# First attention: the softmax sums of the second chunk, added up on GpSimd instead of multiplied on TensorE

## The chip, the cores and the metric

The kernel runs on one core of a Trainium2 chip. A core has TensorE (matrix products into PSUM), VectorE, ScalarE and GpSimd (elementwise work; GpSimd reads and writes SBUF only) and DMA queues; each engine works through its own instructions in the order in which they are written, and semaphores hold one back until another has got far enough. The metric is the device time of one execution in microseconds.

## The reference

A block of two parts on 4 sequences of 1024 tokens with 128 channels. The first part is a causal attention with 16 heads whose keys and values come from a latent of 32 channels; the second a transformer block with its own causal attention (16 heads of 8 channels) and a mixture of experts. The change is in the softmax of the first attention:

```python
latent_bll = jnp.einsum('bld,dc->blc', x_bld, Wkv_down)
k_blhd = jnp.einsum('blc,chk->blhk', latent_bll, Wk_up)
v_blhd = jnp.einsum('blc,chk->blhk', latent_bll, Wv_up)
attn = jnp.einsum('bqhd,bkhd->bhqk', q_blhd, k_blhd) / jnp.sqrt(HD)
mask = jnp.arange(l)[None, :] <= jnp.arange(l)[:, None]
attn = jax.nn.softmax(jnp.where(mask, attn, neg_inf), axis=-1)
y_blhd = jnp.einsum('bhqk,bkhd->bqhd', attn, v_blhd)
return jnp.einsum('bqhd,hdo->bqo', y_blhd, Wout)
```

## The kernel before

Heads go in groups of four; 16 groups (4 sequences of 4 groups) make the first attention, 16 more the second. A group has two chunks of 512 queries. A chunk goes over blocks of 128 keys: four for the first chunk, eight for the second, of which the last four lie on the diagonal and have 512, 384, 256 and 128 columns left. A chunk's key block (all four heads) is called a quad here, twelve to a group.

For each quad TensorE multiplies keys by queries into a bank of `score_ps` (L1106), ScalarE takes the exponential into `probs` (L914), GpSimd zeroes what lies behind the diagonal (L699, diagonal blocks only), and TensorE multiplies by the latent rows into `value_ps` (L1123) and, in the first attention, by ones into `sum_ps`, the third bank of `score_ps` (L1132). Both add up over the key blocks. The four heads take 32 rows of PSUM each. `probs` holds three quads (`PROBS`), so the exponentials of a quad wait for `quad_done` of the third quad before.

At a chunk's end ScalarE copies sums and values out (`drain`, L875), TensorE transposes the sums (`flip`, L1142), VectorE takes their reciprocals, GpSimd widens them (L703), TensorE transposes back (`spread`, L1150) and VectorE multiplies. There is one `value_ps`: the next chunk's values wait for the drain.

Beside that, the row maxima of the next group are found: TensorE multiplies scores into `tile_ps` (L1087), of which there are two, and VectorE takes masked maxima (L1462), 24 tiles to a group. In the first groups of a sequence the middle steps of the sequence before are dealt in between: the projection, two layer norms (statistics, Newton steps L1366 to L1370, application L1359, an addition), the products of the second attention's queries, keys and values, and the rotation (VectorE L1517 to L1528, GpSimd L684 and L687).

The order of all of this is made by a planner (`Plan`) that runs when the kernel is built: it keeps a time for each engine, prices each step, takes the step that TensorE can start first, by rank where several can, and writes the steps in one list. Each engine's program takes its own from that list, in that order. A change of prices or steps therefore deals the whole order anew.

## Time and profile before

| | us |
|---|---|
| median of three runs | 1809.9 (1807.98 to 1811.64) |
| the profiled execution | 1810.96 |
| its span | 1809.2 |

The profile gives for each instruction its engine, line, tiles, start and length, and what ended the idle time before it. Matmuls are pipelined with modelled ends, so that two that follow each other overlap on the page; the distance from start to start is what one costs. A matmul of two f32 operands leaves two records per head. TensorE's clock is given as a share of 2.4 GHz, and 0.50 is 1.2 GHz. A busy engine need not be the one that is waited for: a stretch is to be read from what ends last in it.

### The profile page before, as it was taken

How to read it: one execution, taken by the hardware profiler on the slowest of the kernel's cores; microseconds unless marked ns; L12 is line 12 of the kernel's file. 1: busy time of each engine (PE TensorE's matmuls, PEld its weight loads, DVE VectorE, ACT ScalarE, POOL GpSimd, SP SyncE). 2: the span in 40 equal slices, each digit the busy share in tenths (PEclk: the TensorE clock that was granted, in tenths of full speed). 3: DMA queues.
4: the chain of work that ended last, by engine and by line, in shares of the span. 5: the costliest groups of instructions: out<-in, count | busy, mean ns of one | idle time of the engine just before them, and what ended most of it. 6: DMA issues, size and time to landing. Idle time of an engine off the chain costs nothing. (4 is left out here: it accounts for less than half of the span.)

```text
span 1809.2 us, 28224 instructions
## 1 busy us (share of the span) xinstructions
PE 1561.8 (86%) x9809; PEld 900.5 (50%) x9809; DVE 1170.5 (65%) x3512; ACT 817.9 (45%) x1857; POOL 358.2 (20%) x469
## 2 busy tenths in 40 slices
PE   4789999999999999999999998999999999439930
PEld 3444554545454445555455555554555554328820
DVE  3674666758568566776667878787878873413326
ACT  1125455354435445354554654565544637013312
POOL 1001111012111211013220131122114104035532
PEclk9769999999999999999998998899988989569975
DMA  3311111112112021210111124011101000014441
GB/s 82 70 36 33 31 37 34 25 36 82 36 37 48 2 83 36 48 37 33 53 24 31 35 107 166 19 31 31 26 15 49 20 2 13 21 39 125 118 106 47
DMA packets 69416, 86.18 MB, mean 48 GB/s; under 512 B 12955, under 2 KB 54954, under 8 KB 68761
## 3 DMA queue, kind: packets, MB, share of 16 engines
q1 hardware_dynamic: 65176, 79.07, 16.6%
q0 software_dynamic: 4096, 5.30, 0.9%
q8 instruction: 78, 1.28, 0.3%
q14 instruction: 66, 0.53, 0.1%
HBM read 31.72 MB, written 29.43 MB: 34 GB/s over the span
## 5 line engine op out<-in xcount | busy, mean ns | idle before, releaser
L1462 DVE CUSTOM_DVE_ANT_0 tile_ps<-tile_ps,late_key 128x128 f32<-128x128 f32 (+7 forms) x1024 | 757.5, 782 | 307.2 <-PE tile_ps L1087 302.5
L914 ACT ACTIVATE probs<-score_ps 128x512 f32<-128x512 f32 (+3 forms) x1536 | 671.6, 494 | 613.8 <-PE score_ps L1106 602.5
L699 POOL TENSOR_SCALAR_AFFINE_SELECT probs<-probs 128x512 f32<-128x512 f32 x256 | 166.2, 650 | 976.5 <-ACT probs L914 976.2
L1106 PE MATMUL score_ps<-stack,latent 98*128 98x512 f32 (+2 forms) x768 | 268.5, 403 | 23.9 <-ACT probs L914 17.1
L1087 PE MATMUL tile_ps<-stack,q_all 96*128 96x512 f32 (+2 forms) x768 | 241.8, 406 | 19.2 <-DVE max_of L1462 18.0
L1087 PE MATMUL tile_ps<-latent,stack 96*128 96x512 f32 (+2 forms) x768 | 231.4, 394 | 13.9 <-DVE max_of L1462 9.2
L1106 PE MATMUL score_ps<-q_all,stack 104*128 104x512 f32 (+2 forms) x768 | 233.7, 389 | 2.4 <-ACT probs L914 2.1
L1087 PEld LDWEIGHTS tile_ps<-stack,q_all 96*128 96x128 f32 x768 | 134.2, 206 | 138.5 <-DVE max_of L1462 92.3
L1106 PEld LDWEIGHTS score_ps<-stack,latent 98*128 98x128 f32 x768 | 136.6, 189 | 133.4 <-ACT probs L914 68.5
L1087 PEld LDWEIGHTS tile_ps<-latent,stack 96*128 96x128 f32 x768 | 125.5, 198 | 119.6 <-DVE max_of L1462 89.2
L1106 PEld LDWEIGHTS score_ps<-q_all,stack 104*128 104x128 f32 x768 | 138.7, 200 | 78.3 <-ACT probs L914 56.0
L1123 PE MATMUL value_ps<-probs,latent_rows 128*32 128x512 f32 (+3 forms) x1536 | 164.5, 500 | 3.0 <-ACT attended L875 0.8
L1123 PE MATMUL value_ps<-probs,x_rows 128*9 128x512 f32 (+3 forms) x1536 | 161.8, 493 | 2.9 <-POOL probs L699 1.9
L1132 PE MATMUL score_ps<-probs,ones 128*32 128x512 f32 (+3 forms) x1536 | 159.1, 486 | 0.0
L1462 DVE DVE_READ_ACCUMULATOR2_ANT max_of<- 128x1 f32 x1024 | 145.9, 142 | 0.0
L1132 PEld LDWEIGHTS score_ps<-probs,ones 128*32 128x32 f32 x1536 | 49.4, 110 | 76.0 <-issue 70.5
L720 POOL DMA_INDIRECT token_out<-expert_out,out_at x64 | 62.5, 977 | 78.4 <-DVE expert_out L1716 60.5
L668 POOL DMA_INDIRECT slots_in<-late x64 | 62.9, 982 | 66.0 <-issue 66.0
L976 ACT ACTIVATE hidden<-score_ps,b 128x512 f32<-128x512 f32 x64 | 43.5, 687 | 66.2 <-PE score_ps L1280 66.0
L703 POOL COPY wide_inv<-turn_inv 128x512 f32<-128x512 f32 x32 | 20.5, 640 | 261.2 <-DVE turn_inv L1484 261.2
L1290 PE MATMUL tile_ps<-w,hidden 128*128 128x128 f32 x512 | 59.6, 275 | 0.0
L1280 PE MATMUL score_ps<-expert_in_t,w_parts 128*128 128x512 f32 x192 | 54.3, 419 | 6.0 <-DVE expert_in_t L1699 2.7
(164 smaller groups left out, 1214.7 us busy)
## 6 DMA issues: line engine op xcount, KB each, us to landing
stack<-q_high SPq DMA_DIRECT2D x128, 128.0 KB
stack<-q_low SPq DMA_DIRECT2D x64, 128.0 KB
q_all<-q_scratch SPq DMA_DIRECT2D x48, 128.0 KB
stack<-k_scratch SPq DMA_DIRECT2D x192, 32.0 KB
expert_in<-slots_in SPq DMA_DIRECT2D x8, 516.0 KB, 5.7
q_scratch<-products SPq DMA_DIRECT2D x8, 512.0 KB, 3.1
slots_in<-attended SPq DMA_DIRECT2D x2, 2048.0 KB, 10.7
token_out<-attended SPq DMA_DIRECT2D x2, 2048.0 KB, 18.6
```

Of the source, the lines that this page charges most:

```text
L668: pool.indirect_dma_start(out=slots_in, out_offset=bass.IndirectOffsetOnAxis(ap=put_at[:, k, m:m + 1], axis=0), in_=h2_rows[:, m, :], in_o ...
L699: pool.affine_select(out=part, in_=part, compare_op=ALU.is_ge, fill=0.0, base=0, pattern=[[0, GROUP], [1, P]], channel_multiplier=-1).then ...
L720: pool.indirect_dma_start(out=token_out, out_offset=bass.IndirectOffsetOnAxis(ap=out_at[:, e, m:m + 1], axis=0), in_=expert_out[:, e % 2, ...
L914: act.activation(probs[:, GROUP * (quad % PROBS) + h, off:], score_ps[:, s.bank, off:], ACT.Exp, scale=KDIM ** -0.5 if s.g < FIRST2 else H ...
L976: act.activation(hidden[:, c, f, :], score_ps[:, unit % 2, :], ACT.Gelu, bias=b1[:, e, f:f + 1]).then_inc(hid_done, 1)
L1087: last = pe.matmul(tile[:, col:col + wide], queries_of(s.g, h, STACK, slice(P * qb, P * (qb + 1))), keys_of(s.g, h, STACK, slice(k0, k0 + ...
L1106: pe.matmul(bank_at(s)[:, start:], keys_of(s.g, h, ROWS2, slice(P * kb, P * (kb + 1))), queries_of(s.g, h, ROWS2, slice(BANK * c + start, ...
L1123: last = pe.matmul(value_ps[LATENT * h:LATENT * h + (LATENT if s.g < FIRST2 else HD2 + 1), off:], v, probs[:, GROUP * (quad % PROBS) + h, ...
L1132: last = pe.matmul(sum_ps[LATENT * h:LATENT * (h + 1), off:], ones[:, 0:LATENT], probs[:, GROUP * ((QUADS * s.g + s.what) % PROBS) + h, off:],
L1280: mm = pe.matmul(score_ps[:, unit % 2, :], w1_parts[:, e % 2, low_w, P * f:P * (f + 1)], expert_in_t[:, e % 2, low_x, BANK * c:BANK * (c + ...
L1290: last = pe.matmul(tile_ps[:, 1, BANK * c + P * m:BANK * c + P * (m + 1)], hidden[:, c, f, P * m:P * (m + 1)], w2[:, e % 2, f, :], start=f ...
L1462: ins = dve.tensor_tensor_reduce(row, row, late_key[:, SEQ - keys:], 1.0, MASKED, ALU.add, ALU.max, max_of[:, h, qb:qb + 1])
```

## The change

In the second chunk of the first attention's groups the sums by key block are gone. GpSimd adds up the probabilities in a new SBUF tile `total` (128 x 4 x 512): for the second to fourth key block head by head, right behind each exponential (`add_head`; the first of them adds the first two blocks), for the four diagonal blocks all heads in one instruction behind their mask (`add_masked`). When all are in, TensorE multiplies ones by `total` (`sums_of_total`, four heads of 512 columns), and that is the chunk's sum. `quad_done` of these quads is counted after the values; the exponentials that reuse a place in `probs` wait for the adds of its former quad as well, the drain of the second chunk waits for `summed`, and the first add of a group waits for the former group's product. The planner has the adds on GpSimd, at prices of its own, a step `total`, and two more rules on when values and flips may come. The first chunk and the second attention are as they were.

The core of the diff:

```diff
-        slot = self.used[n - PROBS] if n >= PROBS else 0.0
+        slot = max(self.used[n - PROBS], self.added.get(n - PROBS, 0.0)) if n >= PROBS else 0.0
...
+        if is_added(g, q) and 0 < kb < CB:
+            self.pool = max(self.pool, done) + 1060
...
+                if is_added(g, q):
+                    self.pool += GROUP * (BANK - off) * 2.04 + 100
...
-        if g < FIRST2:
+        if g < FIRST2 and not is_added(g, q):
             done = self.on_pe(2 * (BANK - off) * 0.885, 0, True)
             self.add("sums", g, q)
...
-        if kb == CB * (c + 1) - 1:
+        if kb == CB * (c + 1) - 1 and is_added(g, q):
+            self.special.append((self.added[self.value - 1], "total", g, None))
+        elif kb == CB * (c + 1) - 1:
             self.drains.append((done, g, c))
...
+        total = sb("total", [P, GROUP, BANK], F32, both)
...
+                if s.kind == "score" and is_added(s.g, s.what[0]) and 0 < QUAD_LIST[s.what[0]][1] < CB:
+                    add_head(s)
...
+                        n_masked += 1
+                        if is_added(s.g, s.what[0]):
+                            add_masked(s, n_masked)
...
                     act.wait_ge(quad_done, quad - PROBS + 1)
+                    if is_added(*divmod(quad - PROBS, QUADS)):
+                        act.wait_ge(added, adds_before(*divmod(quad - PROBS, QUADS), GROUP - 1))
...
+                if c and g < FIRST2:
+                    act.wait_ge(summed, g + 1)
...
-                if s.g >= FIRST2:
+                if s.g >= FIRST2 or is_added(s.g, s.what):
                     last.then_inc(quad_done, 1)
...
+                elif s.kind == "total":
+                    sums_of_total(s)
```

The new functions that it calls on GpSimd and TensorE:

```python
def add_head(s):
    q, h = s.what
    _, kb, _ = QUAD_LIST[q]
    at = GROUP * ((QUADS * s.g + q) % PROBS) + h
    first = GROUP * ((QUADS * s.g + q - 1) % PROBS) + h
    if kb == 1:
        if h == 0 and s.g:
            pool.wait_ge(summed, s.g)
        other = probs[:, first, :]
    else:
        pool.wait_ge(added, adds_before(s.g, q - 1, h))
        other = total[:, h, :]
    pool.sem_inc(mask_turn, 1)
    pool.wait_ge(probs_ready, s.unit + 1)
    pool.tensor_tensor(total[:, h, :], probs[:, at, :], other, ALU.add).then_inc(added, 1)

def add_masked(s, masks):
    q, _ = s.what
    _, kb, off = QUAD_LIST[q]
    at = GROUP * ((QUADS * s.g + q) % PROBS)
    pool.wait_ge(added, adds_before(s.g, q - 1, GROUP - 1))
    pool.sem_inc(mask_turn, 1)
    pool.wait_ge(masked, masks)
    part = total[:, :, off:]
    pool.tensor_tensor(part, part, probs[:, at:at + GROUP, off:], ALU.add).then_inc(added, 1)

def sums_of_total(s):
    pe.wait_ge(added, ADDS * (s.g + 1))
    for h in range(GROUP):
        last = pe.matmul(sum_ps[LATENT * h:LATENT * (h + 1), :], ones[:, 0:LATENT], total[:, h, :],
                         start=True, stop=True, skip_group_check=True)
    last.then_inc(summed, 1)
```

GpSimd's program in plain groups (groups 0 to 2), before: the select of each diagonal block, of both chunks, and the widening copies.

```order
L699 AFFINE_SELECT probs<-probs 128x4x128 x6
L703 COPY wide_inv<-turn_inv 128x512
L699 AFFINE_SELECT probs<-probs 128x4x128 x3
L703 COPY wide_inv<-turn_inv 128x512
L699 AFFINE_SELECT probs<-probs 128x4x128 x5
```

The second chunk of such a group after the change:

```order
L732 TENSOR_TENSOR total<-probs 128x512 x4
L732 TENSOR_TENSOR total<-probs,total 128x512 x4
L764 COPY wide_inv<-turn_inv 128x512
L732 TENSOR_TENSOR total<-probs,total 128x512 x2
L764 COPY wide_inv<-turn_inv 128x512
L732 TENSOR_TENSOR total<-probs,total 128x512 x2
L757 AFFINE_SELECT probs<-probs 128x4x128
L743 TENSOR_TENSOR total<-total,probs 128x2048
L757 AFFINE_SELECT probs<-probs 128x4x128
L743 TENSOR_TENSOR total<-total,probs 128x4x384
L757 AFFINE_SELECT probs<-probs 128x4x128
```

Twelve adds by head and four adds of all heads now stand between the selects, and the widening copies stand between the adds.

TensorE's program at the end of group 2, before: from the fifth key block's values of the second chunk to the seventh's (`latent_rows` are the values, `ones` the sums, `tile_ps<-latent,stack` the maxima of the next group but one).

```order
L1123 MATMUL value_ps<-probs,latent_rows 32x512 x4
L1132 MATMUL score_ps<-probs,ones 32x512 x4
L1106 MATMUL score_ps<-stack,latent 128x256 x2
L1094 MATMUL tile_ps<-ident,max_parts 128x128
L1150 MATMUL tile_ps<-ident,wide_inv 128x128 x4
L1106 MATMUL score_ps<-stack,latent 128x256
L1123 MATMUL value_ps<-probs,latent_rows 32x384 x4
L1132 MATMUL score_ps<-probs,ones 32x384 x4
L1106 MATMUL score_ps<-stack,latent 128x256 x5
L1087 MATMUL tile_ps<-latent,stack 128x256 x4
L1106 MATMUL score_ps<-stack,latent 128x512 x2
L1123 MATMUL value_ps<-probs,latent_rows 32x256 x4
```

After the change, from the fifth key block's values to the sixth's, and from the last key block's to the total's product:

```order
L1188 MATMUL value_ps<-probs,latent_rows 32x512 x4
L1171 MATMUL score_ps<-stack,latent 128x384
L1171 MATMUL score_ps<-stack,latent 128x256 x8
L1152 MATMUL tile_ps<-latent,stack 128x256 x4
L1188 MATMUL value_ps<-probs,latent_rows 32x384 x4
```

```order
L1188 MATMUL value_ps<-probs,latent_rows 32x128 x4
L1171 MATMUL score_ps<-stack,latent 128x384
L1152 MATMUL tile_ps<-latent,stack 128x512
L1152 MATMUL tile_ps<-latent,stack 128x256
L1171 MATMUL score_ps<-stack,latent 128x384
L1205 MATMUL score_ps<-total,ones 32x512 x4
```

The values of the diagonal blocks stand later against the scores than before: all scores of the group come ahead of the sixth key block's values, and scores and maxima of the next groups ahead of the total's product.

## Rows read from the trace of the kernel before

**Rows 1.** The page, busy time by engine, and VectorE's costliest group.

```profile
PE 1561.8 (86%) x9809; PEld 900.5 (50%) x9809; DVE 1170.5 (65%) x3512; ACT 817.9 (45%) x1857; POOL 358.2 (20%) x469
...
L1462 DVE CUSTOM_DVE_ANT_0 tile_ps<-tile_ps,late_key 128x128 f32<-128x128 f32 (+7 forms) x1024 | 757.5, 782 | 307.2 <-PE tile_ps L1087 302.5
```

**Rows 2.** Windows: stretch, length, each engine's busy us (instructions), clock, DMA share, GB/s.

```profile
100.00:922.00 822.00, 779.05 (x5263) 409.71 (x5262) 543.16 (x1481) 397.65 (x913) 123.24 (x182) 0.99 0.16 40
922.00:1542.00 620.00, 582.49 (x3463) 335.89 (x3462) 467.29 (x1494) 346.93 (x828) 141.20 (x190) 0.93 0.13 42
207.50:253.10 45.60, 44.51 (x310) 23.08 (x309) 29.07 (x75) 23.33 (x53) 6.19 (x11) 1.00 0.17 37
244.40:256.10 11.70, 11.15 (x97) 6.12 (x98) 4.99 (x23) 5.99 (x16) 3.10 (x5) 1.00 0.02 5
...
330.00:358.10 28.10, 26.40 (x202) 12.26 (x201) 22.66 (x97) 13.61 (x30) 3.18 (x5) 1.00 0.07 21
```

**Rows 3.** Timeline of TensorE, group 2: start us, length, line, tiles, count.

```profile
221.97 0.64 PE L1123 MATMUL value_ps<-probs,latent_rows 128*32 128x256 f32 x8
222.43 0.61 PE L1132 MATMUL score_ps<-probs,ones 128*32 128x256 f32 x8
...
224.34 0.43 PE L1123 MATMUL value_ps<-probs,latent_rows 128*32 128x128 f32 x8
224.58 0.40 PE L1132 MATMUL score_ps<-probs,ones 128*32 128x128 f32 x8
...
226.32 1.06 PE L1123 MATMUL value_ps<-probs,latent_rows 128*32 128x512 f32 x8
227.21 1.04 PE L1132 MATMUL score_ps<-probs,ones 128*32 128x512 f32 x8
228.18 0.62 PE L1087 MATMUL tile_ps<-latent,stack 96*128 96x512 f32 x2
...
248.88 0.85 PE L1123 MATMUL value_ps<-probs,latent_rows 128*32 128x384 f32 x8
249.55 0.83 PE L1132 MATMUL score_ps<-probs,ones 128*32 128x384 f32 x8
```

**Rows 4.** Timeline of GpSimd: rotary products, a diagonal select, a last addition.

```profile
244.46 0.63 POOL L699 TENSOR_SCALAR_AFFINE_SELECT probs<-probs 128x512 f32<-128x512 f32 x1 [22.60 <-ACT probs L914]
...
416.47 2.05 POOL L684 TENSOR_TENSOR products<-qk,rope 128x512 f32<-128x512 f32 x2
...
1765.64 2.34 POOL L729 TENSOR_TENSOR x_rows<-x_back,xn 128x1024 f32<-128x1024 f32 x1 [20.44 <-ACT xn L983]
```

**Rows 5.** Timeline of ScalarE, group 2: second key block's exponentials, and the drain.

```profile
226.13 1.12 ACT L914 ACTIVATE probs<-score_ps 128x512 f32<-128x512 f32 x2
...
256.14 0.60 ACT L875 ACTIVATE sum_inv<-score_ps 128x512 f32<-128x512 f32 x1
```

**Rows 6.** Timelines: VectorE and GpSimd instructions that overlap, and one block that doesn't.

```profile
426.14 1.23 DVE L1520 TENSOR_TENSOR qk<-qk,rope 128x1024 f32<-128x1024 f32 x1
426.32 1.54 POOL L699 TENSOR_SCALAR_AFFINE_SELECT probs<-probs 128x512 f32<-128x512 f32 x1 [0.86 <-ACT probs L914]
427.27 1.10 DVE L1462 CUSTOM_DVE_ANT_0 tile_ps<-tile_ps,late_key 128x896 f32<-128x896 f32 x1
...
1752.42 4.41 DVE L1723 SCALAR_TENSOR_TENSOR xn<-fetched,gate_of,xn 128x128 f32<-128x128 f32 x16 [17.90 <-DMA fetched<-token_out]
...
1762.15 6.50 DVE L1723 SCALAR_TENSOR_TENSOR xn<-fetched,gate_of,xn 128x128 f32<-128x128 f32 x16
```

**Rows 7.** Windows: the first, shortest and last stretch at 0.50, and one before.

```profile
965.70:976.00 10.30, 9.46 (x24) 6.78 (x25) 8.04 (x28) 3.72 (x8) 0.63 (x1) 0.50 0.12 31
...
1453.80:1457.20 3.40, 3.40 (x13) 0.98 (x11) 1.59 (x5) 1.71 (x4) 0.00 (x0) 0.51 0.02 5
...
1470.80:1474.30 3.50, 1.23 (x6) 0.85 (x6) 3.26 (x15) 0.00 (x0) 0.00 (x0) 1.00 0.00 0
1474.30:1488.00 13.70, 12.90 (x43) 10.40 (x43) 9.29 (x43) 2.91 (x6) 0.63 (x1) 0.50 0.01 2
```

More of the change, by code:

```diff
@@ L290, in do_special @@
             self.special.append((self.pool + 60, "spread", g, what))
+        elif kind == "total":
+            done = self.on_pe(2 * BANK * 0.885, ready, True)
+            self.add("total", g, None)
+            self.drains.append((done, g, 1))
         elif kind == "spread":
@@ L334, in choices @@
                     self.drain()
-                held = bool(self.drains)
+                held = bool(self.drains) or any(kind == "total" for _, kind, _, _ in self.special)
                 ready = max(ready, self.chunk_at)
@@ L339, in choices @@
         for k, (ready, kind, g, what) in enumerate(self.special):
+            if kind == "flip" and any(other == "spread" for _, other, _, _ in self.special):
+                continue
             if kind == "turn" and g % GROUPS == 0 and g > FIRST2 and what == 0:
```

23 lines of the change are left out of this document (19 added, 4 removed).

## The prediction

> **What bounds the kernel now.** I read the page's busy times first, then the stages, one group of the first attention in order of time, and last what the other engines wait for. TensorE is busy 86% of the whole span, and VectorE, the next, 65%; VectorE's largest group, the running maximum, spent 307.2 us idle, of which 302.5 ended with a matmul of TensorE [rows 1]. The first attention runs from 100 to 922 us, with TensorE busy for 779.05 of 822 us at a granted clock of 0.99; the second, from 922 to 1542, has 582.49 of 620 at 0.93 [rows 2]. One plain group (207.5 to 253.1, no middle steps in it) takes 45.6 us, with TensorE busy 44.51, VectorE 29.07, ScalarE 23.33 and GpSimd 6.19 [rows 2]. So TensorE sets the pace of the stage that is changed, at its upper clock of 2.4 GHz, and GpSimd is nearly empty there: cutting TensorE's work is worth something, up to the point where GpSimd's chain becomes the later one. The chain of waits is of no help, as it covers the last stretch alone.
>
> **What is removed.** TensorE's price of a product is the distance from its start to the start of the next one. With 512 columns, values start at 226.32, their sums at 227.21 and the next matmul at 228.18: 0.89 us for four heads, and about 0.08 more for the change back to other shapes. The narrower ones are 0.67 (384 columns), 0.46 (256) and 0.24 (128), by the same distances [rows 3]. A group loses the sums of the second chunk, 5 x 0.89 + 0.67 + 0.46 + 0.24 = 5.82 us, and gains one product of 512 columns, 0.97: 4.85 us less, 77.6 us over 16 groups. That is the most that the change can give, if TensorE stays the bound throughout.
>
> **What is added on GpSimd.** Per group 12 adds of 128x512 and four adds over all heads of 2048, 1536, 1024 and 512 elements. The nearest rows are GpSimd's products of the rotary step, two of 512 elements in 2.05 us, and the last additions, 1024 elements in 2.34 us [rows 4]. The first gives 1.025 us for a head's add: 12.3 us. For the 5120 masked elements the two give 10.25 and 11.7 us; I take 10.5, since the second waited for VectorE at its start (below). With four selects of 0.63 us [rows 4] and some 0.3 us of waits for its own results, the chain is 12.3 + 10.5 + 2.5 + 0.3 = 25.6 us. Now the exponentials of the second key block start at 226.13 and the drain is at 256.14 [rows 5], 30.0 us, so by its length alone the chain fits.
>
> It doesn't fit where it stands. From the select of the fifth key block (244.46, [rows 4]) to the drain (256.14) are 11.7 us. Afterwards the same stretch is GpSimd's: 2.5 + 10.5 + 0.3 = 13.3, then the product with the total, 0.97, and about 0.3 until the drain starts: 14.6 us, 2.9 more. Each mask stands behind the add before it in GpSimd's queue, so the values of the later key blocks wait too, and TensorE's product with the total waits for the last add with the next group's maxima and scores queued behind it, and ScalarE's drain waits for that product with the next group's exponentials behind it. Ahead of that stretch lie 37.0 us (207.5 to 244.46), in which four sums go: 3.6 us less. Net -0.7 us a group; a further -0.6 I allow for the next group's scores, which can run during the chain's last two links, as three key blocks of probabilities have room. So **-1.3 us a group, -21 us in all**. Its ends: -77.6, and +2.9 x 16 = +46, if what goes ahead of the stretch is held by VectorE instead (the 24 maxima stand there, and two widening copies in GpSimd's order between the head adds, which wait for VectorE).
>
> **What the adds do to VectorE.** A block of 16 VectorE instructions with two SBUF inputs takes 4.41 us alone and 6.50 with one GpSimd addition of 2.34 us in it [rows 6]: 2.09 us more, so one of them stood still for nearly all of that addition. The other way round, a select of 0.63 us took 1.54 when a VectorE product of 1.23 us with two SBUF inputs was already running [rows 6]. The maxima read PSUM and one SBUF tile, and the maximum of 1.10 us that ran right behind that product, beside the same select, shows no such wait. In the first group of each batch after the first (4, 8 and 12, counted from 0) the norms stand in the second chunk, beside the adds: 17 Newton steps, 8 applications, one addition and two parts. GpSimd then has 16 instructions, 8 head adds and the masked chain, 8 x 1.025 + 13.3 = 21.5 us, during nearly all of which such a VectorE instruction waits. VectorE was busy for 22.66 of 28.10 us in that chunk [rows 2], so at most some 5 us of wait are hidden, less what the maxima that moved out leave. I take 6 us for such a group, and 2 for the three rotations two groups on, which also push GpSimd back by 0.9 each: **+8 a batch, three batches, +24 us**. Ends: 0 (all of it in VectorE's slack) and 3 x (21.5 + 2.7) = +73.
>
> The Trainium skill has this as a rule: Advanced Engine Details and Errata, VectorE Performance Modes, Mode Summary, notes that the second Vector port to SBUF is shared with GpSimd, so that its instructions and VectorE's two-port ones block each other. By that rule the trace agrees, with 6.50 against 4.41 us; without the term the sum would be 1807.
>
> **What the gaps do to the clock.** In the first attention the clock stays at 2.4 GHz. In the second there are nine stretches at 0.50, that is 1.2 GHz, of 3.4 to 13.7 us; the rows show the first, the shortest and the last, and the last came after TensorE had been busy for 1.23 of 3.50 us [rows 7]. In the new end of a group TensorE has what it did from 244.4 to 256.1 (11.15 of 11.70 us busy, [rows 2]) less 1.3 us (2.26 of sums gone, 0.97 of the total added), and that spread over 14.6 us: 67% where it was 95%. In the three batches' first groups it will be less. So I expect the lower clock in about half of the 16 groups, and put 2.3 us on each: half of a stretch of some 9 us lies where TensorE is last again, and half of that is lost. **+18 us.** Ends: 0 and 16 x 4.9 = +79 (every group, all of such a stretch TensorE's).
>
> **What is only moved.** The planner deals the order anew in the second attention too, whose work is the same. I put that at 0, and its ends at one stretch of lower clock more or fewer, 7 us either way.
>
> **The sum.** -21 + 24 + 18 = +21 us. The profiled execution took 1810.96 us (span 1809.2), 1.06 above the median of 1809.9; on that execution the sum gives 1832, on the median **1831**.
>
> **The rivals.**
> - TensorE stays the bound: GpSimd's chain stays under cover, its adds fall into VectorE's slack, and the clock holds. Then -21 us or more: 1789, and 1732 if all 77.6 come. For it: GpSimd has 39 us of 45.6 free, and a chain of 25.6 under 30.0. Against it: the end of the group, 14.6 against 11.7, and the order, which puts all maxima ahead of it. 0.25.
> - The gains and the new waits cancel, each near its middle, to within 0.2%, which is about what a measurement of this kernel can tell from no change: 1810. 0.10.
> - The clock falls in each group and VectorE's waits come near their upper half: -21 + 45 + 60 = +84, 1894. For it: the stretch repeats in all groups. Against it: in the middle groups TensorE has projections and transposes to fill with. 0.12.
> - GpSimd is slower at the masked adds than at the rows I took, at 2.34 us for 1024 or more: +1.2 us a group, all of it in the stretch that ends last, +19, 1850. 0.10. The Trainium skill's rule on this side is GPSIMD Engine Reference, 3.1 and 4.1: elementwise work belongs on VectorE, with 4497 ns for an addition of 2048 elements on GpSimd. By that figure, as an estimate, the 5120 elements cost 11.2 us and the sum would be 1843; the 2.05 us for 1024 here lie lower.
>
> **How the numbers follow.** The forecast (slower by up to about 60 us, through both waits) has 0.43, and with the two slower rivals the chance of slower is 0.65; same 0.10; faster 0.25. The range reaches from the upper end of the first rival, 1788, to 1880, between the forecast and the third: below it lies about 0.10, above it about 0.10.
>
> **What would show it.** The line of the sums falls to a third, 512 records, and the total's line has 128: that part is safe. Right: a group of the plain kind takes 44 to 47 us, GpSimd is busy without a gap from the second key block to the total, TensorE's idle time there ends with GpSimd, VectorE's small steps with two SBUF inputs take several times as long beside the adds as elsewhere, and the first attention has stretches at 0.50. Wrong: a group takes 41 us or less, TensorE's idle time stays near 5%, or the clock stays at 1.00 throughout the first attention.

## The result: 8.8% slower, and the profile after

| | before | after |
|---|---|---|
| median, us | 1810.57 (1807.98 to 1811.64) | 1969.65 (1966.84 to 1974.7) |
| ratio, 95% interval | | 1.0877 [1.0852, 1.0901] |
| span of the profiled execution, us | 1809.2 | 1967.1 |

The change made the kernel slower, as forecast, but by 159 us where the forecast was 21, and outside the range. The page of after, busy time by engine and TensorE's granted clock in 40 slices of the span (tenths), to be set beside [rows 1]:

```profile
PE 1601.4 (81%) x8913; PEld 920.6 (47%) x8913; DVE 1269.6 (65%) x3512; ACT 826.1 (42%) x1857; POOL 780.4 (40%) x725
...
PEclk9578787979888798887988989989898998859975
```

Windows of after (the columns of [rows 2]): the two attentions, then group 3, from the drain before it to that of its first chunk, and on to that of its second:

```profile
100.00:1078.00 978.00, 820.34 (x4383) 431.04 (x4382) 650.26 (x1502) 407.35 (x917) 549.09 (x442) 0.85 0.14 34
1078.00:1698.00 620.00, 580.04 (x3447) 332.97 (x3445) 460.75 (x1474) 344.90 (x823) 131.42 (x181) 0.92 0.13 41
...
289.77:313.55 23.78, 19.75 (x123) 10.72 (x123) 20.50 (x35) 10.07 (x22) 11.40 (x12) 1.00 0.00 1
313.55:347.40 33.85, 30.72 (x132) 14.84 (x132) 10.64 (x38) 13.79 (x30) 21.43 (x16) 0.66 0.22 48
```

The first attention ends at 1078 instead of 922 us: nearly all of the loss lies there, and the second is as long as it was, to 1 us. TensorE has fewer instructions (4383 against 5263) and is busy for longer, 820 against 779 us, as its mean clock fell from 0.99 to 0.85: with two levels, 1.00 and 0.50, that is 0.30 of 978 us, some 290 us, at 1.2 GHz. VectorE is busy with the same work for 650 us instead of 543. GpSimd rose from 123 to 549 and isn't full.

The same group in the kernel before:

```profile
256.14:270.77 14.63, 14.31 (x105) 8.00 (x105) 11.03 (x28) 6.99 (x19) 3.10 (x5) 1.00 0.34 74
270.77:301.79 31.02, 30.24 (x206) 15.06 (x206) 18.05 (x47) 16.33 (x36) 3.10 (x5) 1.00 0.09 19
```

VectorE's work, mostly the next group's maxima, was spread over both chunks; after, two thirds of it stand in the first, where VectorE is busy for 20.50 of 23.78 us. The second has 10.64 us of it left, and TensorE's mean clock there is 0.66. TensorE's products for the maxima alone (stretch, length, busy us with count, clock, DMA share, GB/s), before and after:

```profile
256.14:270.77 14.63, 4.58 (x17) 1.00 0.34 74
270.77:301.79 31.02, 8.98 (x33) 1.00 0.09 19
```

```profile
289.77:313.55 23.78, 8.73 (x30) 1.00 0.00 1
313.55:347.40 33.85, 7.65 (x19) 0.66 0.22 48
```

Of the 19 that are left in the second chunk after the change, none starts before 332.55: its first 19 us have no maxima to fill with. The groups 4, 8 and 12, with the norms, take 78.2 to 79.2 us instead of 56.4.

GpSimd's groups in the first attention of after, each form apart (line, tiles, count, busy us, mean ns of one, idle before it and what ended that):

```profile
L732 POOL TENSOR_TENSOR total<-probs,total 128x512 f32<-128x512 f32 x128 | 159.1, 1274 | 64.4 <-ACT probs L977 64.4
L732 POOL TENSOR_TENSOR total<-probs 128x512 f32<-128x512 f32 x64 | 86.0, 1371 | 70.2 <-ACT probs L977 70.0
...
L743 POOL TENSOR_TENSOR total<-total,probs 128x2048 f32<-128x2048 f32 x16 | 72.6, 4535 | 1.3
L743 POOL TENSOR_TENSOR total<-total,probs 128x1536 f32<-128x1536 f32 x16 | 55.2, 3449 | 1.3
L743 POOL TENSOR_TENSOR total<-total,probs 128x1024 f32<-128x1024 f32 x16 | 37.8, 2360 | 1.3
L743 POOL TENSOR_TENSOR total<-total,probs 128x512 f32<-128x512 f32 x16 | 20.3, 1269 | 1.3
```

Beside [rows 4]: a head's add takes 1.27 to 1.28 us, and the four of a masked chain 4.54 + 3.45 + 2.36 + 1.27 = 11.6. The 1371 ns of the first adds is a mean of two kinds: 58 of the 64 take 1.26 to 1.29 us, and six take 2.2 to 2.3 us, two beside each rotation of VectorE (L1598 and L1602). A group's adds are (159.1 + 86.0) / 16 + 11.6 = 26.9 us, not 22.8.

VectorE's steps in the norms of one sequence, each time over some groups from drain to drain (365 to 560 us before, 425.6 to 671 after; the same columns). Before:

```profile
L1359 DVE TENSOR_SCALAR xn<-xn,mean_var,rstd 128x128 f32<-128x128 f32 x8 | 2.5, 378 | 0.0
...
L1368 DVE SCALAR_TENSOR_TENSOR newton<-newton,var_eps 128x8 f32<-128x8 f32 x6 | 1.0, 167 | 0.2
L1370 DVE SCALAR_TENSOR_TENSOR rstd<-newton,rstd 128x8 f32<-128x8 f32 x6 | 1.0, 165 | 0.1
```

After, the same lines beside the adds:

```profile
L1433 DVE TENSOR_SCALAR xn<-xn,mean_var,rstd 128x128 f32<-128x128 f32 x8 | 9.6, 1268 | 0.0
L1444 DVE SCALAR_TENSOR_TENSOR rstd<-newton,rstd 128x8 f32<-128x8 f32 x9 | 7.3, 809 | 0.2
...
L1442 DVE SCALAR_TENSOR_TENSOR newton<-newton,var_eps 128x8 f32<-128x8 f32 x9 | 3.6, 395 | 0.2
```

They take 2.4 to 4.9 times as long; that such steps would wait beside GpSimd is what [rows 6] let expect. The maxima, which read PSUM, don't: 779 ns on average in the first attention, against 782 before. What the small steps hold up is seen in the timeline of after at a first chunk's end (start us, length, engine, line, tiles, what ended the idle time):

```profile
253.57 4.92 POOL L732 TENSOR_TENSOR total<-probs,total 128x512 f32<-128x512 f32 x4
253.69 4.84 DVE L1544 TENSOR_SCALAR max_parts<-max_of 128x32 fp32r<-128x32 f32 x1
...
258.68 1.22 DVE L1522 CAST q_high<-tile_ps 128x1024 fp32r<-128x1024 f32 x1
259.93 1.22 DVE L1525 TENSOR_TENSOR q_low<-tile_ps,q_high 128x1024 fp32r<-128x1024 f32 x1
261.07 0.25 DVE L1558 RECIPROCAL turn_inv<-tile_ps 128x16 f32<-128x16 f32 x1
...
261.30 0.45 PE L1159 MATMUL tile_ps<-ident,max_parts 128*128 128x128 f32 x1 [6.43 <-DVE q_low L1525]
...
261.69 0.60 ACT L936 ACTIVATE sum_inv<-score_ps 128x512 f32<-128x512 f32 x1 [8.64 <-DVE turn_inv L1558]
...
262.82 1.08 PE L1188 MATMUL value_ps<-probs,latent_rows 128*32 128x512 f32 x4 [1.08 <-ACT attended L936]
```

A step of 0.18 us, the parts (VectorE splits the row maxima into a high and a low half), lasts 4.84 us: it ends at 258.53, when a run of four adds ends (258.49), not when the first of them does. Behind it in VectorE's queue stand the queries' halves and the reciprocals; ScalarE's drain waits 8.64 us for these, TensorE 6.43 us, and then the second chunk's values for the drain.

### The profile page after: what moved, and what is told of

It reads as the page before. It is cut to its first block and busy times, and to the rows that moved or that the text cites. A ratio compares the mean times of both kernels' runs of the same rounds, so it can differ in the third digit from the quotient of the medians.

```text
span 1967.1 us, 26944 instructions
## 1 busy us (share of the span) xinstructions
PE 1601.4 (81%) x8913; PEld 920.6 (47%) x8913; DVE 1269.6 (65%) x3512; ACT 826.1 (42%) x1857; POOL 780.4 (40%) x725
## 5 line engine op out<-in xcount | busy, mean ns | idle before, releaser
L1171 PE MATMUL score_ps<-stack,latent 98*128 98x512 f32 (+2 forms) x768 | 301.3, 438 | 36.7 <-ACT probs L977 33.4
L1152 PE MATMUL tile_ps<-latent,stack 96*128 96x512 f32 (+2 forms) x768 | 260.6, 438 | 63.3 <-DVE max_of L1536 51.7
L1171 PEld LDWEIGHTS score_ps<-stack,latent 98*128 98x128 f32 x768 | 148.8, 207 | 197.4 <-ACT probs L977 142.9
L1152 PEld LDWEIGHTS tile_ps<-latent,stack 96*128 96x128 f32 x768 | 146.4, 227 | 181.5 <-DVE max_of L1536 129.7
L1188 PE MATMUL value_ps<-probs,latent_rows 128*32 128x512 f32 (+3 forms) x1536 | 187.4, 565 | 16.3 <-POOL probs L757 12.3
L743 POOL TENSOR_TENSOR total<-total,probs 128x2048 f32<-128x2048 f32 (+1 forms) x64 | 185.8, 2903 | 5.3
L732 POOL TENSOR_TENSOR total<-probs,total 128x512 f32<-128x512 f32 x128 | 159.1, 1274 | 64.4 <-ACT probs L977 64.4
L732 POOL TENSOR_TENSOR total<-probs 128x512 f32<-128x512 f32 x64 | 86.0, 1371 | 70.2 <-ACT probs L977 70.0
L1041 ACT ACTIVATE hidden<-score_ps,b 128x512 f32<-128x512 f32 x64 | 43.5, 688 | 67.6 <-PE score_ps L1354 67.4
L936 ACT ACTIVATE sum_inv<-score_ps 128x512 f32<-128x512 f32 x32 | 19.1, 598 | 119.7 <-PE score_ps L1197 58.8
L1188 PEld LDWEIGHTS value_ps<-probs,latent_rows 128*32 128x32 f32 x1536 | 32.1, 115 | 66.2 <-issue 31.9
```

What stands on the lines that cost most here:

```text
L732: pool.tensor_tensor(total[:, h, :], probs[:, at, :], other, ALU.add).then_inc(added, 1)
L743: pool.tensor_tensor(part, part, probs[:, at:at + GROUP, off:], ALU.add).then_inc(added, 1)
L1041: act.activation(hidden[:, c, f, :], score_ps[:, unit % 2, :], ACT.Gelu, bias=b1[:, e, f:f + 1]).then_inc(hid_done, 1)
L1152: last = pe.matmul(tile[:, col:col + wide], queries_of(s.g, h, STACK, slice(P * qb, P * (qb + 1))), keys_of(s.g, h, STACK, slice(k0, k0 + ...
L1171: pe.matmul(bank_at(s)[:, start:], keys_of(s.g, h, ROWS2, slice(P * kb, P * (kb + 1))), queries_of(s.g, h, ROWS2, slice(BANK * c + start, ...
L1188: last = pe.matmul(value_ps[LATENT * h:LATENT * h + (LATENT if s.g < FIRST2 else HD2 + 1), off:], v, probs[:, GROUP * (quad % PROBS) + h, ...
```

## The experiments

Each expectation has a theory and a rival, written ahead of the run. Line numbers differ from kernel to kernel. "End" is the start of the last drain of the first attention in the profiled execution: 922.0 us before, 1077.8 after. Ratios are to the kernel before on the same chip.

### Order and adds, taken apart

The kernel after differs from before in three things: the sums are gone, the adds are there, and the steps stand in a new order. Adds of four columns nearly take the second away; the old order (that of the kernel before), with the new work put into it, takes the third away. First the new order with small adds:

```diff
-pool.tensor_tensor(total[:, h, :], probs[:, at, :], other, ALU.add)
+pool.tensor_tensor(total[:, h, 0:4], probs[:, at, 0:4], other[:, 0:4], ALU.add)
...
-part = total[:, :, off:]
+part = total[:, :, off:off + 4]
```

> The changed kernel with each of GpSimd's adds cut to 4 columns a head (the total is then not the sum, so that the output is not the reference's); order, waits and TensorE's work are as in the changed kernel. Theory (GpSimd's adds hold up VectorE and lengthen the group's end; the order itself is sound): 1740 to 1800 us, VectorE's parts at 0.18 us again, at most 3 stretches at 0.50 in the first attention. Rival (the new order of TensorE's and ScalarE's steps is at fault): 1880 us or more.

Measured: 1844.26 us, 1.0188 [1.0157, 1.0219], end 946.1. It lies between the two: nearly without adds the new order is still slower than the kernel before. TensorE's mean clock in the first attention is 0.92, by the two levels some 135 us at 1.2 GHz, where the theory had at most 3 stretches.

Then the old order, with full adds (the change's functions and waits are put in; the product with the total stands where the last sums stood):

```diff
...
 elif s.kind == "sums":
-    sums(s)
+    if not is_added(s.g, s.what):
+        sums(s)
+    elif s.what == QUADS - 1:
+        sums_of_total(s)
```

> The computation of the kernel after (16 adds on GpSimd, one product with the total) in the order of steps that the planner dealt to the kernel before; the product stands where the sums of the last key block stood. The new prices and the new dealing are thereby taken out, the work is that of the change. Theory, the new order carries a part of the loss: with sums and adds both present the new order took 1954 and the old one 1896, 58 us apart, so 1890 to 1930 here. Rival, the loss is the work itself (GpSimd's adds and the waits for them), whatever the order: 1950 to 1985.

Measured: 1887.57 us, 1.0401 [1.0374, 1.0429], end 998.1. That is 2.4 us under the theory's range and 62 under the rival's: the order carries a part of the loss, as the theory had it.

And the old order with small adds:

> The same, with each add cut to four columns a head (the sums are then no longer those of the reference): TensorE's relief in the old order, with next to no work on GpSimd. Theory, the old order would let the relief through: 1735 to 1790, under the kernel before. Rival, an emptier TensorE gives the relief back at the lower clock and at the group's end, as in the new order with small adds (1844): 1810 to 1860.

Measured: 1755.49 us, 0.9671 [0.9642, 0.9701], end 864.4. The theory held.

| end of the first attention, us | small adds | full adds | the adds |
|---|---|---|---|
| old order | 864.4 | 998.1 | +133.7 |
| new order | 946.1 | 1077.8 | +131.7 |
| the order | +81.7 | +79.7 | |

The two add up: from 922.0, the sums' removal gives 57.6 us (adds of four columns included), the adds cost 134, the order 80. The first attention with small adds in the old order and in the new one, then with full adds in the old order (windows, one execution of each kernel):

```profile
100.00:864.40 764.40, 717.70 (x4367) 385.00 (x4367) 546.20 (x1484) 399.11 (x912) 179.48 (x439) 0.97 0.18 43
```

```profile
100.00:946.10 846.10, 776.31 (x4382) 410.30 (x4382) 552.88 (x1502) 407.51 (x916) 178.36 (x442) 0.92 0.16 39
```

```profile
100.00:998.10 898.10, 786.61 (x4362) 416.23 (x4363) 597.07 (x1478) 400.92 (x912) 551.34 (x440) 0.87 0.15 37
```

In the old order the instructions are the same, and the adds make VectorE busy for 51 us more. TensorE's time tells how the 133.7 us come about: it is busy for 68.9 us more with the same instructions, at a mean clock of 0.87 instead of 0.97, and idle for 64.8 us more (111.5 instead of 46.7). In the new order the adds split otherwise, 44.0 us busy and 87.9 idle. The order's price with small adds is 58.6 us busy, at 0.92 instead of 0.97, and 23.1 idle.

What TensorE waits for in the first attention of the old order, small adds first, then full ones (groups of lines):

```profile
L1212 PE MATMUL tile_ps<-ident,wide_inv 128*128 128x128 f32 x124 | 18.8, 273 | 2.5 <-DVE max_of L1527 2.5
...
L1149 PE MATMUL tile_ps<-ident,max_parts 128*128 128x128 f32 x17 | 5.3, 314 | 2.2 <-DVE max_parts L1538 1.3 <-DVE max_of L1527 0.7
```

```profile
L1210 PE MATMUL tile_ps<-ident,wide_inv 128*128 128x128 f32 x124 | 22.7, 313 | 26.3 <-POOL wide_inv L752 24.0 <-DVE max_of L1525 2.3
...
L1147 PE MATMUL tile_ps<-ident,max_parts 128*128 128x128 f32 x17 | 6.0, 352 | 24.9 <-DVE max_parts L1536 21.6 <-DVE attended L1552 2.5 <-DVE max_of L1525 0.7
```

Two waits make up most of the 64.8 us: that for the widening copy behind the adds in GpSimd's queue (24.0 us, none before), and that for the parts on VectorE (21.6 instead of 1.3). In the new order TensorE hardly waits for the copy (1.0 us). GpSimd at the end of group 3 with full adds, old order (timeline):

```profile
297.80 0.66 POOL L745 TENSOR_SCALAR_AFFINE_SELECT probs<-probs 128x512 f32<-128x512 f32 x1
298.54 4.57 POOL L731 TENSOR_TENSOR total<-total,probs 128x2048 f32<-128x2048 f32 x1
303.05 0.61 POOL L752 COPY wide_inv<-turn_inv 128x512 f32<-128x512 f32 x1
303.62 0.64 POOL L745 TENSOR_SCALAR_AFFINE_SELECT probs<-probs 128x512 f32<-128x512 f32 x1
304.34 3.44 POOL L731 TENSOR_TENSOR total<-total,probs 128x1536 f32<-128x1536 f32 x1
...
311.49 1.27 POOL L731 TENSOR_TENSOR total<-total,probs 128x512 f32<-128x512 f32 x1
```

The copy's source was there at 299.5; it starts when the 4.57 us add is over, and TensorE's transposition after it. From the first mask (297.80) to the drain (315.29) are 17.5 us, against 11.7 before and 14.6 in the forecast. TensorE's product with the total takes 1.9 of them, at a mean clock of 0.71 in that stretch, instead of 0.97.

### TensorE's sums put back as unused work

The adds stay and TensorE does the old sums as well. First in the old order, where nobody waits for the total:

```diff
...
+if s.kind == "score" and is_added(s.g, s.what[0]) and 0 < QUAD_LIST[s.what[0]][1] < CB:
+    add_head(s)
...
+    if is_added(s.g, s.what[0]):
+        add_masked(s, n_masked)
```

> The kernel before, its order and all its sums on TensorE kept, with GpSimd's 16 adds a group beside them; nothing uses the total, and only the reuse of a place in probs waits for the adds. Theory (the adds alone cost most of it, by VectorE's waits and GpSimd's slower chain): 1880 to 1950 us, that is over 70 us more than the kernel before. Rival (the cost comes with the product at the chunk's end and the new order): 1810 to 1840 us.

Measured: 1896.35 us, 1.0454 [1.0435, 1.0473], end 1006.4. The theory held: adds whose total nobody uses cost 84 us, by what runs beside them and by what stands behind them (masks, widening copies, and the exponentials that reuse a place in `probs`).

In the new order:

```diff
...
+if is_added(s.g, s.what):
+    for h in range(GROUP):
+        last = pe.matmul(sum_ps[LATENT * h:LATENT * (h + 1), off:], ones[:, 0:LATENT],
+                         probs[:, GROUP * (quad % PROBS) + h, off:], ...)
```

> The changed kernel with all its adds, and TensorE's sums of the second chunk put back in the same way, overwritten by the total's product. Theory (TensorE waits for GpSimd and VectorE there, so the sums fit into its gaps and keep its clock up): 1950 to 1975 us, no slower than the changed kernel by more than 5, with under 200 us at 0.50 in the first attention against 276. Rival (TensorE still bounds): 2010 us or more.

Measured: 1954.14 us, 1.0784 [1.075, 1.0818], end 1059.5. The theory held. TensorE has 16 x 5.82 = 93 us more to do, at the upper clock's prices, and the kernel is 15 us shorter; the mean clock in the first attention is 0.93, not 0.85:

```profile
100.00:1059.50 959.50, 853.06 (x5408) 433.35 (x5407) 629.97 (x1504) 407.66 (x916) 551.12 (x442) 0.93 0.14 35
```

VectorE is busy for 20 us less as well (630 against 650), so a part of the gain may be that its steps meet fewer adds; the two were not taken apart.

In the new order with small adds:

> The kernel with adds of 4 columns (1844 us), and TensorE's sums of the second chunk put back as work that nobody uses: after each key block's values the same four products by ones into the sums' bank, which the total's product overwrites (the output is not the reference's, as the total lacks most columns). Theory (without the sums TensorE is so empty at a group's end that it falls to 1.2 GHz, and that eats the relief): stretches at 0.50 in the first attention fall from 123 us to under 40, and the time is the same or lower, 1800 to 1845 us, though TensorE does 93 us more. Rival (the clock matters little, the order waits elsewhere): the time rises by 40 us or more, over 1885.

Measured: 1897.01 us, 1.047 [1.0447, 1.0494], end 1004.5. The rival held: with TensorE's old work in full and next to nothing on GpSimd, the first attention of the new order is 82 us longer than that of the kernel before. Of this the total's product is 17 us. The mean clock is 0.96 instead of 0.99, by the two levels some 50 us more at 1.2 GHz, which can account for 25 us at most. So the order has a price, of some 40 us at least, that is neither TensorE's work nor its clock.

### What is in the new order

A transposition of the sums (flip) needs one of two tiles, and so do the maxima. In group 3 of the kernel before, the flip of the former chunk starts 5.9 us after its drain (262.0, drain at 256.14); after the change it starts 19.3 us after it (309.1, drain at 289.77), behind all maxima of the first chunk. TensorE's flips of that group in the trace of before, then of after (durations in ns, least, middle, most; first and last start in us):

```profile
L1142 PE MATMUL tile_ps<-ident,sum_inv x8: 270/272/299, 262.0 to 291.0; 128*128 128x128 f32 x8
```

```profile
L1214 PE MATMUL tile_ps<-ident,sum_inv x8: 272/347/421, 309.1 to 319.1; 128*128 128x128 f32 x8
```

In the next run the planner's rank of the flip was raised, so that it goes ahead of the maxima:

```diff
-found.append((ready if kind == "total" else max(ready, tile), 1.5, "special", k))
+found.append((ready if kind == "total" else max(ready, tile), -1 if kind == "flip" else 1.5, "special", k))
```

> The kernel after with one rank in the planner changed: a flip goes before the maxima when both want the next tile. In the kernel after the flip of a group's second chunk stands behind all maxima of the next group's first chunk; the drain of the first chunk waits for it, the second chunk's values wait for that drain, and the second chunk is left with hardly a maximum between its scores and values. Theory, this is a good part of what the new order costs (80 us): 1895 to 1940. Rival, the new order costs elsewhere: 1955 to 1985.

Measured: 1950.91 us, 1.0726 [1.0677, 1.0776], end 1062.2. It lies between the two: 16 of the 80 us are gone at the end. The plain groups fell from 54 to 59 us to 51.5 to 52.4 (the last, 15, to 54.2). But the rank deals everything anew (group 10 rose from 55.9 to 62.5 us), so the 16 us are not the flips' price alone. In the next run the planner's prices of the adds are those that the trace shows:

```diff
-self.pool = max(self.pool, done) + 1060
+self.pool = max(self.pool, done) + 1290
...
-self.pool += GROUP * (BANK - off) * 2.04 + 100
+self.pool += GROUP * (BANK - off) * 2.27 + 100
```

> The kernel after with the planner's prices of the adds set to what the trace shows (1290 instead of 1060 ns a head, 2.27 instead of 2.04 ns an element) and nothing else. Theory, the flips behind the maxima are the cause and stay there, so the time stays: 1955 to 1985. Rival, the new order is bad because the adds are priced too low: 1890 to 1935.

Measured: 1962.07 us, 1.0791 [1.0741, 1.0842], end 1075.3. Truer prices change next to nothing; as to them the theory held. Then the adds cost nothing in the planner's account:

```diff
-self.pool = max(self.pool, done) + 1060
+self.pool = max(self.pool, done) + 0
...
-self.pool += GROUP * (BANK - off) * 2.04 + 100
```

> The kernel after, with the planner's prices of the adds set to zero and nothing else: the planner then deals as if GpSimd had only its masks and copies, while the work is the same. Theory, the new order is bad because the planner knows of the adds: it holds the later masks and values back and deals the maxima ahead of them, so that the second chunk has none left beside its scores; without the prices the order comes near that of the kernel before, and the time near the 1888 of that order: 1875 to 1925. Rival, the missing sums alone make the new order (TensorE's account is shorter, whatever GpSimd costs): 1950 to 1985.

Measured: 1926.28 us, 1.0635 [1.0605, 1.0665], end 1031.0: just outside the theory's range, and 47 us of the 80 at the end. By groups it is clearer: the plain ones take 47.3 to 49.5 us and those with norms 64.3 to 66.8, as in the old order (48.7 to 49.5 and 67.0 to 67.4); only the groups 6, 10 and 14 take 69 to 71 where the old order has 53 to 55, some 46 us in all. So in the plain groups and those with norms it is the planner's prices of the adds that make the bad order. That they do so by holding the later values back, for masks that it expects late, with the maxima dealt ahead of them, is read from the order and was not tried by itself. The groups 5, 9 and 13 are no worse in the new order (52.4 to 53.4 us, against 56.5 to 57.0 in the old one with full adds). Why groups 6, 10 and 14 are dealt worse was not tried; the change's two new rules on values and flips stayed in this run, and no run leaves them out.

### What waits for the adds

The parts on ScalarE (their high half alone, the low half left out):

```diff
-parts(most)
+pass
...
+act.activation(max_parts[:, 0, :], max_of[:].rearrange("p h n -> p (h n)"), ACT.Copy, scale=-1.0)
```

> The changed kernel with the two small VectorE steps that split the maxima (parts) replaced by one ScalarE copy of the high part; the low part is left out, which shifts scores and sums alike. Theory (parts waits for a run of adds and everything on VectorE behind it): the plain groups get 3 to 6 us shorter, the groups with norms stay at 78 us, 1880 to 1925 us in all. Rival (the length of GpSimd's chain at the group's end is what costs): within 15 us of the changed kernel, 1955 or more.

Measured: 1950.02 us, 1.0757 [1.0739, 1.0775], end 1044.0. 20 us less, the end 34 us earlier, 5 us below the rival's range: the parts cost, though not as much as expected.

The control, the same edit in the kernel before:

> The kernel before, with the parts on ScalarE (their high half alone) and nothing else: the control for the runs that have it. Parts take 7.5 us of VectorE in the first attention there, so the theory is 1803 to 1813, no difference. Rival, the place in VectorE's queue matters by itself: 1780 to 1798.

Measured: 1850.7 us, 1.0194 [1.0168, 1.022], end 940.7. Neither: it is 34 us slower, about half in each attention. The edit has a price of its own; if it has that price in the kernel after too, the parts' wait costs more than the former run gained. Why the edit costs so much was not tried.

A pause between the adds, each head add waiting for the one before:

```diff
...
-pool.wait_ge(added, adds_before(s.g, q - 1, h))
+pool.wait_ge(added, adds_before(s.g, q, h) - 1)
```

> The changed kernel; each of GpSimd's adds by head also waits for the add before it to be finished, so that there is a gap between two of them. Theory (a VectorE step waits until GpSimd has a gap, so for a whole run of adds): the wait of parts falls from up to 4.8 us to at most 1.3 a step, 1920 to 1955 us. Rival (VectorE waits for one add anyway, the run is chance): parts as before, and 12 x 0.08 us a group more, 1970 to 1985 us.

Measured: 1963.9 us, 1.0846 [1.0817, 1.0875], end 1067.3. VectorE's 17 first parts fell from 34.0 to 6.6 us, so it is the unbroken run of adds that holds VectorE. But the kernel gained only 6 us, between the two expectations and no more than the intervals leave open. So in the new order the parts' long wait is not the larger part of the loss, for all that stands behind it in the timeline above: the two edits that take it away gain 6 and 20 us, each with a price of its own in that.

The first four head adds turned into products of the same shape:

```diff
-pool.tensor_tensor(total[:, h, :], probs[:, at, :], other, ALU.add)
+pool.tensor_tensor(total[:, h, :], probs[:, at, :], other, ALU.mult if kb == 1 else ALU.add)
```

> The kernel after with the first four head adds of a group turned into products (probabilities of the first two key blocks multiplied; the sums are no longer those of the reference). One look at the time of an instruction of the same shape and operands. Theory, a product takes 1.03 to 1.08 us where the addition takes 1.27 to 1.37: the operation sets the price. Rival, it takes 1.25 to 1.37 as well: the operands or the neighbours set it.

The groups of that run, products in the second line:

```profile
L732 POOL TENSOR_TENSOR total<-probs,total 128x512 f32<-128x512 f32 x128 | 159.1, 1275 | 63.3 <-ACT probs L977 63.3
L732 POOL TENSOR_TENSOR total<-probs 128x512 f32<-128x512 f32 x64 | 86.0, 1372 | 70.3 <-ACT probs L977 70.0
```

1372 ns as products, 1371 as additions, with the same six long ones among them (without these, 1.26 to 1.30 us in either kernel): the rival held, the operation is not what sets the price.

### Less of the change

Only the first four key blocks on GpSimd, the diagonal ones' sums on TensorE, newly planned:

```diff
-    return g < FIRST2 and QUAD_LIST[q][0] == 1
+    return g < FIRST2 and QUAD_LIST[q][0] == 1 and QUAD_LIST[q][1] < CB
```

> Only the first four key blocks of the second chunk are added up on GpSimd, head by head (12 adds); the total's product comes ahead of the fifth block's values, and the diagonal blocks' sums stay on TensorE and are added to it. The planner prices a head's add at 1290 instead of 1060 ns and deals the order anew. Theory (the masked adds, in the way of masks, values and VectorE's norms at the group's end, cost the most): 1800 to 1860 us. Rival (any adds beside VectorE's steps cost about the same each): 12 of 16 adds and 15 of 27 us of GpSimd's time remain, so over 1890.

Measured: 1864.84 us, 1.0274 [1.0233, 1.0316]: 5 us above the theory's range, 25 under the rival's. And with the parts on ScalarE:

> The same with the parts on ScalarE (high part alone). Theory (parts is the VectorE step that meets the head adds in every group): 10 to 30 us less than the kernel without that edit, and near or under the kernel before, 1785 to 1835 us. Rival (no such wait is left once the masked adds are gone): within 5 us of it.

Measured: 1843.72 us, 1.0173 [1.0137, 1.0209]: 21 us less, as the theory had it, though above its range of times. In both kernels the second attention takes 642 to 644 us instead of 619; in the first of the two its work is unchanged, so a new order costs there too.

The same (parts on ScalarE too) in the old order, and not in the groups with norms:

```diff
+def adding(g):
+    return g < FIRST2 and (g % 4 > 0 or g == 0)
```

> Before's order; GpSimd adds up the first four key blocks only, and not in the groups 4, 8 and 12, where the norms stand; the diagonal blocks' sums stay on TensorE, which takes the total in behind the sixth block; the parts are on ScalarE, their high half alone. Per group of the 13 others TensorE loses 4 x 0.89 us and gains 0.97, 2.6 us, 34 in all. Theory, the adds cost where VectorE's small steps meet them or where a group's end waits for them, and both are avoided here: 1775 to 1805. Rival, the adds cost in every group as much as they save (the maxima, or the lower clock): 1812 to 1850.

Measured: 1837.56 us, 1.0117 [1.0089, 1.0145]. That is in the rival's range, but with the parts on ScalarE, which cost 34 us in the control. With the parts back on VectorE:

> As the run with before's order and adds of the first four key blocks outside the groups 4, 8 and 12 (1838), but with the parts on VectorE as in the kernel before. Theory, the parts on ScalarE cost there what they cost the kernel before (34 us), the adds themselves gain a little: 1795 to 1810, or a ratio of 0.985 to 0.998. Rival, on VectorE the parts wait for the adds and that costs as much: 1825 to 1850.

Measured: 1807.09 us, 0.9965 [0.9945, 0.9986]. The theory held. And with adds only in the groups that gained or stayed level there:

```diff
-    return g < FIRST2 and (g % 4 > 0 or g == 0)
+    return g < FIRST2 and (g in (1, 2, 3, 6, 7, 10, 11, 14, 15))
```

> As the run with before's order, first four key blocks and the parts on VectorE (1807), with the adds only in the groups 1, 2, 3, 6, 7, 10, 11, 14 and 15. In that run the plain groups took 43.1 us where the kernel before has 45.6, the groups 5, 9 and 13 2.3 to 3.4 us more than before, group 0 1.9 more. Theory, each group keeps its own result: some 10 us less than that run, 1793 to 1802. Rival, what a group loses only moves to its neighbours: 1805 to 1812.

Measured: 1798.82 us, 0.9926 [0.9902, 0.9949]. The theory held, and this version beats both kernels, by 0.7% the one before. Its first attention:

```profile
100.00:910.10 810.10, 759.64 (x5049) 403.35 (x5047) 550.48 (x1483) 397.58 (x913) 261.90 (x290) 0.98 0.16 41
```

The plain groups but the last take 43.1 to 43.4 us instead of 45.6 to 46.0, nearly the 2.6 us less that the diff takes from TensorE (the last, 15, takes 45.8 instead of 44.6). The adds are covered there, the mean clock is 0.98, and the total's product is taken in well ahead of the group's end.

## Why the prediction was wrong

The sign was right, and for a reason that was forecast: in the old order too the adds cost more than the sums give. The size failed, at the steps below. In the first attention, with the forecast's terms put together by what the runs take apart (-77.6 + 56.6 is its -21):

| term | forecast, us | measured, us | by |
|---|---|---|---|
| sums gone, one product more | -77.6 at most | -57.6 | before to old order with small adds |
| adds: group's end, VectorE, clock | +56.6 + 24 + 18 = +98.6 | +133.7 | old order, small to full adds |
| new order | not priced | +79.7 | old to new order, full adds |
| sum | +21 | +155.8 | |

**What bounds the kernel** was read rightly: TensorE, at its upper clock but for some 20 us near the start, which the forecast passed over (its mean clock is 0.90 from 100 to 200 us). In the plain groups the removal gave 4.6 of the 4.85 us expected (45.6 to 41.0, old order, small adds); the groups with norms gave only 1 to 3, where VectorE is nearly as busy ([rows 2], last).

**The step that failed most** is the one on what is only moved: "The planner deals the order anew in the second attention too, whose work is the same. I put that at 0". In the kernel after the second attention did stay, 620.1 us against 619.2; the first attention's new order was seen ("the order, which puts all maxima ahead of it", among the reasons against the first rival) and never given a price, and it cost 80 us. Where to look could have been had from the order: in group 3, 30 of the 49 products for the maxima ahead of the first chunk's drain, the flip behind them, and the first 19 us of the second chunk without any. What exactly in the order costs stays open in part: without the planner's prices of the adds the end comes 47 of the 80 us earlier.

**GpSimd's adds** were priced from the nearest row by operation, the rotary products: 1.025 us a head and 10.5 for the masked ones. They took 1.27 to 1.28 and 11.6, with the six held-up adds 26.9 instead of 22.8 us a group, and a product in the same place takes the same. The other row that I had, 2.34 us for 1024 elements [rows 4], was the nearer one (2.36 here). The slow masked adds were a rival at +19 us; its mechanism is there. The Trainium skill's GPSIMD Engine Reference, section 3.1, gives 4497 ns for an addition of 2048 elements; the trace agrees, with 4535.

**The group's end** was the right place and too short: 17.5 us against my 14.6 in the old order. The masked adds take 1.1 more, a widening copy stands in between (0.6), and the product with the total runs at the lower clock (0.9 more). TensorE's wait for that copy, 24.0 us in all in the old order, was in no term. The sign that TensorE's idle time there would end with GpSimd mostly failed in the kernel after: from 130 to 1080 us its products waited 48.1 us for VectorE's maxima, 33.4 for ScalarE's exponentials and 12.3 for GpSimd's masks.

**VectorE beside the adds.** The mechanism is there: the same small step takes 1268 instead of 378 ns. The Trainium skill's rule that VectorE's second SBUF port is shared with GpSimd, whose instructions and VectorE's two-port ones block each other (Advanced Engine Details and Errata, VectorE Performance Modes, Mode Summary), agrees with that. The rotations held GpSimd back too, two adds each by 1.0 us, where I took 0.9 a rotation. Two things were wrong. I read from [rows 6] that a step waits for one add, and it waits for a whole unbroken run of them; and I counted the groups with norms and the rotations alone and priced the parts of all other groups at nothing. The parts were 42 us of VectorE in after (7 before), and what stood behind them waited too. In the old order the groups with norms lost 12 to 14 us by the adds where plain ones lost 7 to 9, so some 5 more, near the 6 that I took; in the new order they lost 17 to 19.

**The clock** fell as expected in kind, four times as much in size: some 290 us of the first attention at 1.2 GHz, where half of 16 stretches of 9 us would have been 72. In the old order, where the instructions are the same, the adds take it from 0.97 to 0.87 and keep TensorE busy for 69 us longer; the term was 18. That the lower clock costs in the new order fits the unused sums, which shorten the kernel by 15 us; how much of the 290 us lies on the path was not measured.

**The rivals.** That TensorE stays the bound fell, and so did the cancelling. The clock in each group with VectorE's upper half (1894) named what happens and was 76 us short, about the price of the order. The old order's 1888 lies close to it by luck in part: the forecast's relief of 77.6 us was 20 too large, and the rival's costs, +161.6 beside it, 28 too large.

Of what would show it: TensorE's sums in the first attention fell to 512 records and the total has 128; stretches at 0.50 came; VectorE's small steps took several times as long. A plain group took 54 to 59 us, not 44 to 47, and GpSimd was not busy without a gap: its head adds waited 135 us for the exponentials in all.

## What to carry to other kernels

Where a scheduler deals the order, an edit has two prices, that of the work and that of the new order; put the new work into the old order once, and the two come apart (134 and 80 us here). Before work goes to an engine that is nearly idle, ask what stands behind it in that engine's queue (here a widening copy, with 24 us of waits in the old order) and which small steps of the others wait while it runs: here a step of 0.18 us took 4.84. And the useful part of such a change may be the part that nothing waits for: four blocks instead of eight, in the groups with room, in the old order, gained 0.7% where the whole cost 8.8%.

## What was not expected of the hardware

- A VectorE step on SBUF waited for all of four GpSimd adds that ran back to back (4.84 us). With a semaphore wait between the adds the 17 such steps fell from 34.0 to 6.6 us in all.
- GpSimd's product and addition of 128x512 cost the same (1372 and 1371 ns on average), yet the rotary products of 512 elements take 1047. The operation doesn't make that difference; what does (the operands, their places) was not tried.
- More work made the kernel faster: with 93 us of unused products TensorE had a mean clock of 0.93 instead of 0.85 in the first attention, and the time fell by 15 us.
